# A graph-and-experts layer on eight cores: the tail by tiles of 128 rows, a PSUM bank for each tile and branch, and an eight-column gate operand

### Which function is being tuned?

```python
# GNN: two branches over one adjacency
ax1 = adj @ layernorm(x);  ax2 = adj @ x2            # 4096 x 4096 times 4096 x 128
for each branch: h = (2 + eps) * ax;  3 times: h = relu(h @ W[i].T + b[i])
x1 = x + concat(h1, h2) @ Wm.T + bm
# FFN: a shared MLP and four experts, the best two kept
f = layernorm(x1)
shared = relu(relu(f @ sW1 + sb1) @ sW2 + sb2) @ sW3 + sb3
expert e = relu(relu(f @ eW1[e] + eb1) @ eW2[e] + eb2) @ eW3[e] + eb3    # 128 -> 128 -> 64 -> 128
gates = softmax(f @ gW + gb); topv, topi = top_k(gates, 2); w = softmax(topv)
out = x1 + shared + sum over the two kept experts of w * expert
```

### What was edited?

Nearly every step of the tail is split into two, one for each tile of 128 rows. Each tile of each branch gets a PSUM bank. `conv` steps are now numbered 4 * layer + 2 * branch + tile. `input`, `merge`, `moments`, `aggregate`, a separate `eps`, `normalise`, `rstd`, `features`, the last part of `out`, `result` and the store are split as well (four stores of 64 KB). First layers, second layers, `rows`, `spread` and `pair` keep 256 columns.

The main loop is unchanged, but half 0 of the last two chunks now starts with branch 0 (`last_high`, `last_low`), then branch 1. The orders of all four engines are new. GpSimd copies the low part of the gate weight next to the high part, so that one matmul of eight columns gives two of the three products of the logits; VectorE adds these two after the bias in a step more. The rounding of the first-layer weights is two ScalarE steps. `mlp` 7 moves from bank Z to W, and `spread` and `out` change banks. The wait for the weights stands only before the first layer of half 0.

```diff
+GATE = N_FIRST * P
...
 TENSOR_TAIL = (
-    (0, "last_half", 1), (1, "last_chunks", 4), (1, "last_chunks", 5), (1, "last_chunks", 6), (1, "last_chunks", 7),
-    (0, "last_half", 0), (0, "conv", 1), (1, "last_chunks", 0), (0, "conv", 0), (0, "conv", 3), (1, "last_chunks", 1),
-    (0, "conv", 2), (0, "conv", 5), (1, "last_chunks", 2), (0, "conv", 4), (1, "last_chunks", 3), (1, "conv", 1),
-    (0, "merge", 0), (1, "conv", 0), (1, "conv", 3), (1, "conv", 2), (1, "conv", 5), (1, "conv", 4), (0, "features", 0),
-    (1, "merge", 0), (0, "logits", 0), (0, "mlp", 0), (0, "mlp", 1), (0, "mlp", 2),
-    (0, "mlp", 3), (0, "mlp", 4), (0, "mlp", 5), (1, "features", 0), (0, "mlp", 6), (1, "logits", 0), (1, "mlp", 0),
-    (1, "mlp", 1), (0, "rows", 0), (1, "mlp", 2), (0, "mlp", 7), (1, "mlp", 3), (1, "mlp", 4),
-    (1, "mlp", 5), (1, "mlp", 6), (0, "spread", 0), (0, "out", 0), (1, "rows", 0), (1, "mlp", 7), (0, "out", 1),
-    (1, "spread", 0), (0, "out", 2), (1, "out", 0), (1, "out", 1), (1, "out", 2),
+    (0, "last_high", 0), (0, "last_low", 0), (0, "last_half", 1), (0, "conv", 0), (0, "conv", 1),
+    (1, "last_chunks", 0), (1, "last_chunks", 1), (0, "conv", 2), (0, "conv", 3), (0, "conv", 4), (0, "conv", 5),
+    (1, "last_chunks", 4), (0, "conv", 6), (1, "last_chunks", 5), (1, "last_chunks", 6), (1, "last_chunks", 7),
+    (0, "conv", 8), (0, "conv", 7), (0, "conv", 10), (1, "last_chunks", 2), (1, "last_chunks", 3), (0, "conv", 11),
+    (0, "conv", 9), (0, "merge", 0), (1, "conv", 2), (1, "conv", 3), (0, "merge", 1), (1, "conv", 0), (1, "conv", 1),
+    (1, "conv", 6), (1, "conv", 7), (1, "conv", 4), (1, "conv", 5), (1, "conv", 10), (1, "conv", 8), (1, "conv", 11),
+    (1, "conv", 9), (0, "features", 0), (1, "merge", 0), (0, "features", 1), (1, "merge", 1), (0, "logits", 0),
+    (0, "mlp", 0), (0, "mlp", 1), (0, "mlp", 2), (0, "mlp", 3), (0, "mlp", 4), (1, "features", 0), (0, "mlp", 5),
+    (1, "features", 1), (0, "mlp", 6), (0, "mlp", 7), (1, "logits", 0), (1, "mlp", 0), (1, "mlp", 1), (1, "mlp", 2),
+    (0, "rows", 0), (1, "mlp", 3), (1, "mlp", 4), (1, "mlp", 5), (0, "out", 0), (0, "spread", 0), (1, "mlp", 6),
+    (1, "mlp", 7), (1, "rows", 0), (0, "out", 1), (0, "out", 2), (0, "out", 3), (1, "spread", 0), (1, "out", 0),
+    (1, "out", 1), (1, "out", 2), (1, "out", 3),
 )
...
 SCALAR_TAIL = (
...
+    (0, "input", 0), (0, "input", 1), (1, "partial", 0), (0, "conv", 0), (0, "conv", 1), (0, "first", 0),
+    (0, "conv", 4), (0, "conv", 5), (0, "first", 1), (0, "conv", 8), (0, "conv", 9), (0, "sel", 0), (1, "conv", 0),
+    (1, "conv", 1), (1, "conv", 4), (1, "conv", 5), (1, "conv", 8), (1, "conv", 9), (0, "features", 0),
+    (0, "features", 1), (0, "mlp", 0), (0, "mlp", 1), (0, "mlp", 2), (0, "exp", 0), (0, "mlp", 3), (0, "mlp", 4),
+    (1, "features", 0), (1, "features", 1), (0, "mlp", 5), (0, "exp", 1), (0, "mlp", 6), (0, "mlp", 7),
+    (1, "mlp", 0), (1, "mlp", 1), (1, "exp", 0), (0, "rows", 0), (1, "mlp", 2), (1, "mlp", 3), (1, "exp", 1),
+    (1, "mlp", 4), (1, "mlp", 5), (1, "mlp", 6), (1, "mlp", 7), (1, "rows", 0),
 )
 VECTOR_TAIL = (
...
+    (0, "input", 2), (0, "input", 3), (1, "partial", 1), (0, "conv", 2), (0, "conv", 3), (0, "conv", 6),
+    (1, "input", 2), (1, "input", 3), (0, "conv", 7), (0, "conv", 10), (1, "input", 0), (1, "input", 1),
+    (0, "conv", 11), (0, "merge", 0), (1, "conv", 2), (1, "conv", 3), (0, "moments", 0), (0, "merge", 1),
+    (0, "aggregate", 0), (0, "moments", 1), (0, "eps", 0), (0, "aggregate", 1), (1, "conv", 6), (0, "eps", 1),
+    (1, "conv", 7), (0, "normalise", 0), (1, "conv", 10), (0, "normalise", 1), (1, "conv", 11), (0, "features", 0),
+    (1, "merge", 0), (1, "moments", 0), (0, "features", 1), (1, "merge", 1), (1, "aggregate", 0), (1, "moments", 1),
+    (1, "eps", 0), (1, "aggregate", 1), (0, "logits", 0), (1, "eps", 1), (0, "max", 0), (1, "normalise", 0),
+    (0, "less", 0), (1, "normalise", 1), (0, "compare", 0), (0, "sum", 0), (0, "ties", 0), (0, "inverse", 0),
+    (0, "rank", 0), (0, "gates", 0), (1, "features", 0), (1, "features", 1), (0, "kept", 0), (0, "kept_sum", 0),
+    (0, "kept_inverse", 0), (0, "weights", 0), (0, "weights_lo", 0), (1, "logits", 0), (1, "max", 0), (1, "less", 0),
+    (1, "sum", 0), (1, "compare", 0), (1, "inverse", 0), (1, "ties", 0), (1, "gates", 0), (1, "rank", 0),
+    (1, "kept", 0), (1, "kept_sum", 0), (1, "kept_inverse", 0), (1, "weights", 0), (1, "weights_lo", 0),
+    (0, "pair", 0), (0, "pair", 1), (0, "out", 0), (0, "out", 1), (1, "pair", 0), (1, "pair", 1), (1, "out", 0),
+    (1, "out", 1),
 )
 GPSIMD_TAIL = (
-    (0, "rstd", 0), (0, "brow", 0), (1, "rstd", 0), (0, "brow", 1),
+    (0, "brow", 0), (0, "rstd", 0), (0, "rstd", 1), (0, "brow", 1), (1, "rstd", 0), (1, "rstd", 1),
 )
...
-        HALF_BANKS = ((0, 5, 3, 2), (1, 4, 7, 6))
+        HALF_BANKS = ((6, 5, 3, 2), (1, 4, 7, 0))
         def ps(which, part):
             return banks[:, HALF_BANKS[part.half]["WXYZ".index(which)], part.cols]
-        CONV_BANK, MERGE_BANK, FEATURES_BANK, GATE_BANK = "XY", "Z", "Y", "W"
-        MLP_BANK, ROWS_BANK, SPREAD_BANK, OUT_BANK = "XZYWXZYZ", "X", "WX", "ZY"
+        CONV_BANK, MERGE_BANK, FEATURES_BANK, GATE_BANK, LAST_BANK = ("ZX", "WY"), "ZX", "WY", "W", "XY"
+        MLP_BANK, ROWS_BANK, SPREAD_BANK, OUT_BANK = "XZYWXZYW", "X", "ZX", "WY"
+
+        def ps_tile(which, part, i):
+            return banks[:, HALF_BANKS[part.half]["WXYZ".index(which)], tile_cols(part.tiles[i])]
...
-            return ps(GATE_BANK, part)[:, 0:HALF_T * NEXP].rearrange("p (t e) -> p t e", e=NEXP)
+            return ps(GATE_BANK, part)[:, 0:HALF_T * 2 * NEXP].rearrange("p (t e) -> p t e", e=2 * NEXP)
...
             for part in halves:
-                sp.wait_ge(out_ready[part.half], 1)
-                sp.dma_start(out_rows[:, part.ts, :], by_tile(y[:, part.cols])).then_inc(stored, 16)
-            sp.wait_ge(stored, 32)
+                for i, t in enumerate(part.tiles):
+                    sp.wait_ge(out_ready[part.half], i + 1)
+                    sp.dma_start(out_rows[:, t, :], y[:, tile_cols(t)]).then_inc(stored, 16)
+            sp.wait_ge(stored, 16 * T)
...
+            pool.wait_ge(first_lo_ready, 1)
+            nc.gpsimd.tensor_copy(first_hi[:, GATE + NEXP:GATE + 2 * NEXP], first_lo[:, GATE:GATE + NEXP].bitcast(F32)
+                                  ).then_inc(gate_pair_ready, 1)
...
                 act.wait_ge(weights_landed, 16)
-                nc.scalar.activation(first_hi[:], w_plain[:, W_FIRST * P:W_COLS], ACT.Copy
+                cols = slice(k * FIRST_COLS // 2, (k + 1) * FIRST_COLS // 2)
...
+                layer, i = k // 4, k % 2
+                act.wait_ge(bias_cols_landed, 16)
+                act.wait_ge(conv_mm[0][part.half], 2 * layer + i + 1)
+                relu(work[:, BRANCH[0], tile_cols(part.tiles[i])], ps_tile(CONV_BANK[0][i], part, i), layer
+                     ).then_inc(conv_in[0][part.half], 1)
...
+            def moments_x1(part, i):
+                dve.wait_ge(x1_ready[part.half], i + 1)
+                bn_stats(XG, x1, part.tiles[i:i + 1]).then_inc(half_part[part.half], 1)
+
+            def aggregate_x1(part, i):
+
+                dve.wait_ge(half_part[part.half], i + 1)
+                bn_aggr(XG, part.tiles[i:i + 1]).then_inc(half_stats[part.half], 1)
+
+            def eps_x1(part, i):
+                t = part.tiles[i]
+                plus_eps(XG, slice(t, t + 1), half_stats[part.half], half_var[part.half], i + 1)
+
+            def normalise_x1(part, i):
+                normalise(XG, x1, ln_x1, part.tiles[i:i + 1], half_rstd[part.half], half_ln[part.half], i + 1)
...
             def biased_logits(part, _):
                 dve.wait_ge(gate_mm[part.half], 1)
                 dve.wait_ge(gate_bias_landed, 16)
-                nc.vector.tensor_tensor(logits_sb[:, part.ts], gate_ps(part),
+                nc.vector.tensor_tensor(gd[:, part.ts], gate_ps(part)[:, :, 0:NEXP],
                                         gate_bias[:].unsqueeze(1).to_broadcast([P, HALF_T, NEXP]), ALU.add
+                                        ).then_inc(gate_sum[part.half], 1)
+                dve.wait_ge(gate_sum[part.half], 1)
+                nc.vector.tensor_tensor(logits_sb[:, part.ts], gd[:, part.ts], gate_ps(part)[:, :, NEXP:2 * NEXP], ALU.add
                                         ).then_inc(logits_ready[part.half], 1)
...
+            def result(part, i):
+                cols = tile_cols(part.tiles[i])
+                dve.wait_ge(out_mm[part.half], i + 1)
+                nc.vector.tensor_tensor(y[:, cols], banks[:, HALF_BANKS[part.half]["WXYZ".index(OUT_BANK[i])], 0:P],
+                                        x1[:, cols], ALU.add).then_inc(out_ready[part.half], 1)
...
+            def last_high(part, _):
+                pe.wait_ge(z_hi_act, XG - 1)
+                for c, k in last_nodes():
+                    pe.wait_ge(adj_lo_ready, ready(c))
```

(67 more changed lines are left out.)

154 lines of the change are left out of this document (53 added, 101 removed).

### What does the profiler show before the change?

How to read it: one execution, slowest core, us unless ns; L and a number is a source line. 1 busy time by engine, 2 the same in 40 slices (tenths; PEclk the granted TensorE clock), 3 DMA queues, 4 the chain that set the end, 5 groups by cost and what they waited for, 6 DMA issues and landing times.

```text
span 82.5 us, 1202 instructions; the slowest of 8 cores (81.1 to 82.5 us)
## 1 busy us (share of the span) xinstructions
PE 74.3 (90%) x367; PEld 54.4 (66%) x367; DVE 52.5 (64%) x189; ACT 45.2 (55%) x87; POOL 26.7 (32%) x33
## 2 busy tenths in 40 slices
PE   4992499989999999999999999999988997899970
PEld 1340244457867888888888889997863793866760
DVE  1333027399499999989999953532477479656250
ACT  6004000794979797987979790046322558496400
POOL 4040015408409366390845705101706035000000
PEclk9999999999999999999999999999999999999999
DMA  0899999999999999999999961000000000000011
GB/s 20 252 161 240 313 316 340 337 329 326 359 298 321 321 346 350 327 333 295 318 235 316 314 213 45 8 0 0 0 0 0 0 0 0 4 8 0 0 64 64
DMA packets 5602, 14.78 MB, mean 179 GB/s; under 512 B 1230, under 2 KB 1884, under 8 KB 4828
## 3 DMA queue, kind: packets, MB, share of 16 engines
q1 hardware_dynamic: 5596, 14.71, 57.0%
HBM read 14.45 MB, written 0.26 MB: 178 GB/s over the span
## 4 chain that ended last, share of the span: by engine, by line
PE 62%; DMA 17%; SPq 7%; DVE 5%; ACT 3%; issue 2%; ACTq 0%
DMA adj_raw<-in_adj_dram 17%; PE banks L750 14%; PE banks L742 13%; PE banks L746 13%; PE banks L833 6%; PE banks L936 4%; SPq L291 3%; PE banks L900 3%; PE banks L848 3%; SPq L288 2%; SPq L285 2%; ACT work L429 2%; DVE adj_lo L488 1%; PE banks L864 1%; ACT adj_hi L395 1%
## 5 line engine op out<-in xcount | busy, mean ns | idle before, releaser
L742 PE MATMUL banks<-adj_hi,z_hi 128*128 128x512 f32 (+1 forms) x64 | 24.3, 382 | 0.0
L750 PE MATMUL banks<-adj_lo,z_hi 128*128 128x512 f32 (+1 forms) x64 | 23.3, 367 | 0.4 <-DVE adj_lo L488 0.4
L746 PE MATMUL banks<-adj_hi,z_lo 128*128 128x512 f32 (+1 forms) x64 | 19.8, 363 | 0.0
L395 ACT ACTIVATE adj_hi<-adj_raw 128x1024 fp32r<-128x1024 f32 x14 | 14.1, 1051 | 9.5 <-DMA adj_raw<-in_adj_dram 9.4
L488 DVE TENSOR_TENSOR adj_lo<-adj_raw,adj_hi 128x1024 fp32r<-128x1024 f32 x14 | 17.0, 1219 | 3.1 <-ACT adj_hi L395 3.1
L401 ACT ACTIVATE z_raw<-z_raw,shift,rstd 128x128 f32<-128x128 f32 x30 | 12.4, 484 | 7.0 <-DVE shift L530 6.9
L345 POOL TENSOR_TENSOR z_lo<-z_raw,z_hi 128x512 fp32r<-128x512 f32 x7 | 9.0, 1290 | 20.5 <-DVE z_hi L512 20.5
L340 POOL TENSOR_TENSOR rstd<-var,mhalf 128x4 f32<-128x4 f32 (+1 forms) x10 | 11.7, 1169 | 12.1 <-DVE var L524 12.1
L429 ACT ACTIVATE work<-banks,bcol 128x256 f32<-128x256 f32 x22 | 9.6, 472 | 8.5 <-PE banks L833 5.2
L750 PEld LDWEIGHTS banks<-adj_lo,z_hi 128*128 128x128 f32 x64 | 12.1, 188 | 3.1 <-DVE adj_lo L488 1.3
L742 PEld LDWEIGHTS banks<-adj_hi,z_hi 128*128 128x128 f32 x64 | 12.1, 188 | 2.8 <-ACT z_hi L407 0.5
(11 more groups left out here) (84 smaller groups left out, 80.3 us busy)
## 6 DMA issues: line engine op xcount, KB each, us to landing
adj_raw<-in_adj_dram SPq DMA_DIRECT2D x5, 1024.0 KB, 19.4
z_raw<-in_x_dram SPq DMA_DIRECT2D x16, 256.0 KB, 15.7
adj_raw<-in_adj_dram SPq DMA_DIRECT2D x6, 512.0 KB, 11.4
w_plain<-in_weights_dram SPq DMA_DIRECT2D x1, 1152.0 KB, 18.3
...
```

Source lines behind the costliest of these rows:

```text
L395: nc.scalar.activation(adj_hi[:, (c - NATIVE) % SPLIT_RING], adj_raw[:, c], ACT.Copy).then_inc(adj_hi_ready, 1)
L742: return nc.tensor.matmul(dst, z_hi[:, v, CW * c + k, :], by_rows(adj_hi[:, (c - NATIVE) % SPLIT_RING], k)[:, cols], start=start, stop=False)
L746: return nc.tensor.matmul(dst, z_lo[:, v, CW * c + k, :], by_rows(adj_hi[:, (c - NATIVE) % SPLIT_RING], k)[:, cols], start=False, stop=stop)
L750: return nc.tensor.matmul(dst, z_hi[:, v, CW * c + k, :], by_rows(adj_lo[:, c], k)[:, cols], start=False, stop=stop)
```

### What were the times without the change?

| | us |
|---|---|
| median of 3 runs | 84.56 |
| the 3 runs | 84.30, 84.56, 84.92 |
| the profiled execution | 84.27 |
| its span on core 2, the slowest | 82.5 |
| spans of the 8 cores | 81.1 to 82.5 |

### What was expected?

TensorE's tail was taken as the bound: 25.8 us own work, 3.7 us waits. A 2.2 us gain, less 0.5 for further waits, left 1.7: 84.27 - 1.7 = 82.6, plus 0.29 for the median, 82.9 us; range 81.3 to 84.9.

### What happened to the run time?

Faster: a run takes 3.8% less time than it did.

The changed kernel takes 81.39 us (median of 4 runs, 81.29 to 81.59) against 84.59 (4 runs, 84.3 to 84.92): ratio 0.9624, 95% interval 0.9583 to 0.9665. The forecast was 82.9 in a range from 81.3 to 84.9, so the sign is as foretold and the time lies just inside the range, but the gain is 3.2 us where 1.7 was forecast. All ratios here compare fast runs with fast runs.

What follows compares the result with a forecast made beforehand.

Steps and rivals of the forecast that it cites:

- What bounds the tail: From 50.38 to 79.91 us: TensorE's own work is 25.8 us of 29.5, and 3.7 us are waits at hand-offs.
- The walk's places: Step-by-step times of TensorE's tail in the new order, ending at 77.7 and not 79.91 us: 2.2 us gained.
- the price of a tile matmul: Convs split into tiles of 128 columns: 0.25 us each, twelve splits adding 0.84 us, bounds 0 and 1.8.
- Merge's 1.01: Price of one merge on TensorE: 1.01 us for eight 128-column records, 0.126 each.
- Two smaller prices: TensorE's second-layer expert step at 0.58 us, and the two transposes of `features` at 0.41, twice 0.2.
- The 0.7 allowed for waits under full queues: Stages after 54.69 and after 70.41 us: 0.25 + 0.43 of waits on top of those already counted.
- it just closes: Half 1's tile convs: four tiles in flight give 1.0 us of TensorE work a layer against a 0.87 round trip.
- Nothing new waits: Start of the tail, branch 0 first: z_lo of the last group ends at 50.41 us and is wanted at 51.34.
- one-column roots: GpSimd's inverse root split by tiles: 0.36 us for each one-column step, bounds 0.35 and 0.695.
- VectorE as the bound: Rival at half 1's convs and half 0's statistics: costlier small steps use up the 1.7 gain, 84.5 us; chance 0.17.
- The gate chain: Rival: half 1's chain from its logits ends last, taking back 0.7, 83.6 to 83.8 us; chance 0.06.
- Exposed hand-offs: Rival on TensorE: each of 24 tile convs exposes 0.15 us, 3.6 in all, 86.0 us; chance 0.11.

Runs made afterwards that it cites:

- the doses: Changed kernel with 8 or 24 one-column copies more on VectorE: ratios to the kernel before 0.9644 and 0.9670, tails 26.54 and 27.15 us.

### Why was the prediction right, and where it was too small?

- **What bounds the tail:** right. TensorE's own work hardly changed (the splits cost 0.07, the operand gives 0.45) and the waits went.
- **The walk's places** are best read on core 7, whose main loop ended at 50.37 us, as before on core 2 (50.38), and which was not late. The first addition of merge starts at 59.26 (forecast 59.8), the logits of half 0 at 64.57 after a wait of 0.43 (65.0 after 0.4), those of half 1 at 68.65 (69.4), and TensorE's last record ends at 76.84 (78.2, the walk itself 77.7). So every place is early, by 0.4 to 0.8, and the end by 1.36.

```profile
60.12 2.68 PE banks L859 x20
...
64.57 0.24 PE banks L900
```

- **The step that was mis-sized is the price of a tile matmul,** taken as 0.25 from merge. Measured, four records take 0.45, so 0.224. For 24 convs and 8 merge matmuls that is 32 x 0.026 = 0.83 us too much. Merge's 1.01 was taken for the cost of its matmuls, though eight records at 0.112 are 0.90; the weight loads ahead of the two merges wait 0.6 us in all for ScalarE's relu, and the row took in the part of this that did not show as idle time.
- **Two smaller prices were high in the same way.** Two expert steps in a row take 1.01, priced 2 x 0.58: 0.30 for the four. A transpose takes 0.11 and not 0.2: 0.36 for four, of which the forecast had given 0.2 back.
- **The 0.7 allowed for waits under full queues** was nearly the right size in the wrong place, which is luck. It was meant for the stages after 54.69 and after 70.41, and there the walk alone was long enough (its last stage was 8.3 us and took 8.2). But half 1's convs and merge hide 0.44 + 0.23 = 0.67, for which the walk had nothing: it said of the tiles' round trip that "it just closes". Together the terms make 0.83 + 0.30 + 0.16 + 0.03 = 1.32 of the 1.36.
- **"Nothing new waits" at the start** was wrong on core 4: z_lo was looked at and z_hi was not, and the first matmul waits 0.53 for it. That core's tail is 0.8 longer.
- **GpSimd:** one-column roots were priced at 0.36 and took 0.55. VectorE had other steps to do meanwhile. That GpSimd's steps and VectorE's stretch each other was not seen; it is worth 0.30 in the kernel before.
- **VectorE as the bound** fell: it was busy 3.44 of 4.02 us in the stage in question, and its `feat_lo` ended at 64.63 and not later than 65.6. By the doses it lay some 0.8 us off.
- **The gate chain** never ended last: the weights of half 1 were ready at 73.28, and `rows` took them at 73.81.
- **Exposed hand-offs** fell: the 48 records of the tile convs have no idle time before them, and the 0.44 hidden in half 1's ten convs is 0.04 each, under the 0.09 from which this rival would have decided.
- The Trainium skill, "VectorE: DVE Perf Modes", section "The TRN2 errata — SBUF-src ops pay a fixed extra latency per instruction", says that each small step pays a fixed cost, and its table has such a cost for PSUM sources too. This trace agrees: a relu, which reads PSUM, fell only from 481 to 344 ns for half the columns. The advice against small tiles did not decide here, because VectorE was not what TensorE waited for in bulk; it waited for the whole half.
